# Joined normalization and first edge stage, edge attributes in the third edge stage, paired scales in the second

## The diff under test

Five things are done. The barriers on both sides of the normalization's end are taken out: SyncE and GpSimd wait instead for the gathered rows and for the stored blocks. `keys_late` and `needs` run before the first pair, no longer between pairs 1 and 8. The attribute loads and dot products move from pairs 3 to 6 of the first edge stage to pairs 3 to 10 of the third. In the second edge stage ScalarE copies the gather's indices (`e2_ring`), in place of VectorE, and a gather waits for the bias of the pair six back, no longer for the sums of the pair five back. The square root, reciprocal, scale and bias of that stage are done for two pairs at once, the scale straight from the gathered rows without the copy `enorm`; the join, the statistics and the sums are ordered anew, and the sums come one pair later.

```diff
--- before.py
+++ after.py
...
@@ -467,7 +474,8 @@
         R1 = phase("runs", NPAIR, "first second", SC)
         CL = phase("clear", 1, "zrow zeroed")
         Z1 = phase("last_runs", 1, "made close total last:16")
-        E2 = phase("edge", NPAIR, "ring joined bn mv std rs sc nb h", GP)
+        E2 = phase("edge", NPAIR, "ring joined bn mv h", GP)
+        D2 = phase("edge", NPAIR // 2, "std rs sc nb")
         R2 = phase("runs", NPAIR, "first second scaled", SW)
         Z2 = phase("last_runs", 1, "made close total last:16")
         GL = {n: [m * len(range(u, NGROUP, SLOTS)) for u in range(SLOTS)] for n, m in (("load", 16), ("scat", 16 * GROUP))}
@@ -537,7 +545,7 @@
 
             return ps[:, p.w * 512:p.w * 512 + 2 * P]
 
-        def sums_vector(v, between):
+        def sums_vector(v):
 
             def body(p):
                 v.wait_ge(E0["kt"].sem, E0["kt"].after(p.q + 1))
@@ -547,7 +555,6 @@
                     i = nc.vector.tensor_scalar(seq[:, p.w, c, :], turned_keys(p), src_f[:, bass.ds(p.q * 2 + c, 1)],
                                                 None, ALU.is_equal)
                 i.then_inc(E0["s"].sem, 1)
-                between(p)
                 v.wait_ge(E0["s"].sem, E0["s"].after(p.q + 1))
                 for c in range(2):
                     i = nc.vector.tensor_tensor_reduce(out=junk[:, c, :], in0=seq[:, p.w, c, :], in1=earlier[:, c, :],
@@ -927,7 +934,8 @@
             sp.wait_ge(S0["lde"].sem, S0["lde"].after(16 * 6))
             end_phase(sp, SP)
             ln_sync(sp, A0, x)
-            end_phase(sp, SP)
+            for u in range(SLOTS):
+                sp.wait_ge(P0["scat"][u].sem, P0["scat"][u].after(16 * len(range(u, NGROUP, SLOTS))))
 
             def load_target_rows(p):
                 if needed(p.q - RING + 1):
@@ -939,18 +947,7 @@
                 if p.u % 2 == 0:
                     sp.dma_start(t_xs[bass.ds((p.r * UNROLL + p.u) * (CW // 2), CW), 0:XW1].rearrange("(p k) f -> p k f", k=8),
                                  zrow).then_inc(S0["clear"].sem, 16)
-            for q in range(4):
-                load_target_rows(Pair(0, q))
-            for i in range(4):
-                for lo, hi in ((0, 112), (112, LASTP)):
-                    sp.dma_start(eas[i][lo:hi], ea[lo * T:hi * T, :].rearrange("(p t) d -> p t d", t=T)
-                                 [:, i * EH:(i + 1) * EH, :]).then_inc(AE["ld"][i].sem, 16)
-                n = min(max(LASTN - i * EH, 0), EH)
-                if n:
-                    lo = LASTP * T + i * EH
-                    sp.dma_start(eas[i][LASTP:P, 0:n, :], ea[lo:lo + n, :].rearrange("(p t) d -> p t d", p=1)) \
-                        .then_inc(AE["ld"][i].sem, 16)
-            for q in range(4, RING):
+            for q in range(RING):
                 load_target_rows(Pair(0, q))
             sp.wait_ge(C0["keys"].sem, C0["keys"].after(1))
             sp.dma_start(t_key.rearrange("(p t) -> p t", t=T), keyi[:, :]).then_inc(C0["kept"].sem, 16)
@@ -1043,6 +1040,17 @@
             for u in range(SLOTS):
                 sp.wait_ge(L2["stx"][u].sem, L2["stx"][u].after(16 * len(range(u, NB + 1, SLOTS))))
             end_phase(sp, SP)
+
+            sp.wait_ge(AE["v"].sem, AE["v"].after(1))
+            for i in range(4):
+                for lo, hi in ((0, 112), (112, LASTP)):
+                    sp.dma_start(eas[i][lo:hi], ea[lo * T:hi * T, :].rearrange("(p t) d -> p t d", t=T)
+                                 [:, i * EH:(i + 1) * EH, :]).then_inc(AE["ld"][i].sem, 16)
+                n = min(max(LASTN - i * EH, 0), EH)
+                if n:
+                    lo = LASTP * T + i * EH
+                    sp.dma_start(eas[i][LASTP:P, 0:n, :], ea[lo:lo + n, :].rearrange("(p t) d -> p t d", p=1)) \
+                        .then_inc(AE["ld"][i].sem, 16)
 
             def keep_runs3(p):
                 sp.wait_ge(R3["second"].sem, R3["second"].after(p.q + 1))
@@ -1144,7 +1152,8 @@
             gp.wait_ge(S0["ldk"].sem, S0["ldk"].after(16 * 6))
             gp.sem_inc(tick, 1)
             gather_ahead(gp)
-            end_phase(gp, PO)
+            gp.wait_ge(P0["written2"].sem, P0["written2"].after(NB + 1))
+            gp.sem_inc(tick, 1)
             sums_pool(gp)
             end_phase(gp, PO)
 
@@ -1356,27 +1365,8 @@
             link(nc.vector.reciprocal(dis[0][:, :], dis[0][:, :]))
             end_phase(v, VE)
             ln_vector(v, A0, dis[0])
-            end_phase(v, VE)
-
-            def attributes(i):
-
-                n = min(max(LASTN - i * EH, 0), EH)
-                v.wait_ge(AE["ld"][i].sem, AE["ld"][i].after(48 if n else 32))
-                nc.vector.tensor_tensor(prod[0:LASTP], eas[i][0:LASTP], aeb[0:LASTP, :].rearrange("p (a d) -> p a d", a=1)
-                                        .to_broadcast([LASTP, EH, DE]), ALU.mult).then_inc(AE["v"].sem, 1)
-                v.wait_ge(AE["v"].sem, AE["v"].after(4 * i + 1))
-                nc.vector.tensor_reduce(se[0:LASTP, i * EH:(i + 1) * EH], prod[0:LASTP], AX.X, ALU.add).then_inc(AE["v"].sem, 1)
-                v.wait_ge(AE["v"].sem, AE["v"].after(4 * i + 2))
-                if n:
-                    nc.vector.tensor_tensor(prod[96:P, 0:n], eas[i][96:P, 0:n], aeb[96:P, :]
-                                            .rearrange("p (a d) -> p a d", a=1).to_broadcast([P - 96, n, DE]), ALU.mult) \
-                        .then_inc(AE["v"].sem, 1)
-                    v.wait_ge(AE["v"].sem, AE["v"].after(4 * i + 3))
-                    nc.vector.tensor_reduce(se[96:P, i * EH:i * EH + n], prod[96:P, 0:n], AX.X, ALU.add) \
-                        .then_inc(AE["v"].sem, 1)
-                    v.wait_ge(AE["v"].sem, AE["v"].after(4 * i + 4))
-
-            late = [1]
+
+            late = [2]
 
             def chain(i):
 
@@ -1412,26 +1402,19 @@
                 chain(vec.memset(hcol[0][:, :], 1.0))
                 chain(vec.tensor_tensor_scan(normd[:, :], cont[:, :], hcol[0][:, :], 0.0, ALU.mult, ALU.add))
 
-            def e0_between(pair):
-                if isinstance(pair.q, int) and pair.q == 0:
-                    nc.vector.memset(se[:, :], 0.0)
-                    nc.vector.memset(cont[:, 0:1], 0.0)
-                    nc.vector.memset(keyend[:, T - 1:T], float(2 * NR))
-                    nc.vector.tensor_tensor(cont[:, 1:T], dst_f[:, 1:T], dst_f[:, 0:T - 1], ALU.is_equal) \
-                        .then_inc(C0["made"].sem, 1)
-                    v.wait_ge(C0["made"].sem, C0["made"].after(1))
-                    nc.vector.scalar_tensor_tensor(out=keyend[:, 0:T - 1], in0=cont[:, 1:T], scalar=float(2 * NR),
-                                                   in1=dst_f[:, 0:T - 1], op0=ALU.mult, op1=ALU.add)
-                if isinstance(pair.q, int) and pair.q == 1:
-                    keys_late()
-                if isinstance(pair.q, int) and pair.q == 8:
-                    needs()
-                if isinstance(pair.q, int) and 3 <= pair.q < 7:
-                    attributes(pair.q - 3)
+            nc.vector.memset(cont[:, 0:1], 0.0)
+            nc.vector.memset(keyend[:, T - 1:T], float(2 * NR))
+            nc.vector.tensor_tensor(cont[:, 1:T], dst_f[:, 1:T], dst_f[:, 0:T - 1], ALU.is_equal).then_inc(C0["made"].sem, 1)
+            v.wait_ge(C0["made"].sem, C0["made"].after(1))
+            nc.vector.scalar_tensor_tensor(out=keyend[:, 0:T - 1], in0=cont[:, 1:T], scalar=float(2 * NR),
+                                           in1=dst_f[:, 0:T - 1], op0=ALU.mult, op1=ALU.add).then_inc(C0["made"].sem, 1)
+            v.wait_ge(C0["made"].sem, C0["made"].after(2))
+            keys_late()
+            needs()
             nc.vector.tensor_tensor(aside.rearrange("p (q c) -> p q c", c=4),
                                     spare.rearrange("p (a c) -> p a c", a=1).to_broadcast([P, T // 4, 4]),
                                     src_f[:, 0:T].rearrange("p (q c) -> p q c", c=4), ALU.subtract)
-            sums_vector(v, e0_between)
+            sums_vector(v)
             v.wait_ge(C0["turned"].sem, C0["turned"].after(1))
             nc.vector.tensor_scalar(share[:, :], ps[:, 0:P], dst_f[:, T - 1:T], None, ALU.is_equal) \
                 .then_inc(C0["shared"].sem, 1)
@@ -1530,34 +1513,45 @@
             run_close_vector(v, Z1, last1[:, 0:D], D)
             end_phase(v, VE)
 
-            def e2_ring(p):
-                if needed(p.q - RING + 1):
-                    v.wait_ge(R2["second"].sem, R2["second"].after(p.q - RING + 1))
-                nc.vector.tensor_scalar(gidx[:, p.k, :], src_i[:, bass.ds(p.q * 2, 2)], 1.0, None, ALU.mult) \
-                    .then_inc(E2["ring"].sem, 1)
-
-            def e2_meanwhile(p):
-                nc.vector.tensor_scalar(enorm[:, p.w, :], gx[:, p.k, :, XW1 + D], 1.0, None, ALU.mult)
-
-            def e2_stats(p):
+            def e2_join(p):
                 v.wait_ge(E2["gath"][p.k].sem, E2["gath"][p.k].after(p.n * 32 + 32))
```

(98 more changed lines are left out.)

## The program it belongs to

```python
h = maximum(layernorm(x), 0);  x = x + L0(h)   # x + h + relu(agg(h) @ W.T + b), degree-normalized sums over edges
h = maximum(layernorm(x), 0);  x = x + L1(h)   # relu(h[src] @ W[edge_type] + b), summed by target
h = maximum(layernorm(x), 0);  x = x + L2(h)   # two GCN layers (128 -> 64), then a two-layer decoder
h = maximum(layernorm(x), 0);  x = x + L3(h, edge_attr_32)
# L3: e = leaky_relu(s_src[src] + edge_attr @ a_e + s_dst[dst]); softmax over the edges of a target; weighted sum
```

## Where the time went without the edit

| | time in the profile |
|---|---|
| normalization's last work on VectorE, first edge stage's first scatter (L530) | about 890 us, 927.7 us |
| first edge stage, last scatter (L530) begins | 1724.4 us |
| GpSimd in 1100 to 1200 us | 54 scatters, 82.75 us busy |
| 1600 to 1700 us | 53 scatters, 82.31 us busy |
| 1040 to 1100 us | 32 scatters, 49.06 us busy |
| 920 to 1020 us | 24 operations of GpSimd |
| second edge stage: joins of rows (L1544) begin | 3571.5 to 4175.1 us, 196 of them |
| VectorE, ScalarE, GpSimd busy in 3700 to 3800 us | 77.28, 56.79, 61.42 us |
| third edge stage: gathers (L690, t_y) begin | 5074.9 to 5634.4 us, 392 of them |
| VectorE, GpSimd busy in 5200 to 5300 us | 26.22, 66.88 us |

### Profiler output for the unedited kernel

How to read it: one execution, slowest core, us unless ns; L and a number is a source line. 1 busy time by engine, 2 the same in 40 slices (tenths; PEclk the granted TensorE clock), 3 DMA queues, 4 the chain that set the end, 5 groups by cost and what they waited for, 6 DMA issues and landing times. The chain is left out here.

```text
span 8176.0 us, 113351 instructions
## 1 busy us (share of the span) xinstructions
PE 3640.3 (45%) x18429; PEld 2728.5 (33%) x18429; DVE 5156.1 (63%) x20258; ACT 2884.6 (35%) x7124; POOL 5012.8 (61%) x4720
## 2 busy tenths in 40 slices
PE   7534366656667777730016665002783333332000
PEld 1111255546656666620015554001562122121000
DVE  7877787768877776767767666223672444445444
ACT  0444211147733333335556555000231444443222
POOL 0476488864456666656667751666776666664666
PEclk9665599988888898865558777556997555555555
DMA  6577687779932222246679996113894333332333
GB/s 264 182 242 237 168 148 138 140 188 291 291 94 77 77 77 77 77 116 173 171 232 350 329 306 227 45 44 114 310 329 140 85 86 86 86 86 69 121 115 103
DMA packets 1168522, 1326.52 MB, mean 162 GB/s; under 512 B 231275, under 2 KB 968789, under 8 KB 1157938
## 3 DMA queue, kind: packets, MB, share of 16 engines
q1 hardware_dynamic: 961680, 1002.76, 38.3%
q0 software_dynamic: 206768, 323.00, 16.7%
HBM read 706.30 MB, written 646.54 MB: 165 GB/s over the span
## 5 line engine op out<-in xcount | busy, mean ns | idle before, releaser
L690 POOL DMA_INDIRECT dense<-t_xs,ends x784 | 780.1, 995 | 568.1 <-issue 199.3
L1810 PE MATMUL ps<-dense,w 128*128 128x256 f32 x3136 | 823.1, 421 | 214.7 <-DVE dense L1519 192.4
L1810 PEld LDWEIGHTS ps<-dense,w 128*128 128x128 f32 x3136 | 648.2, 212 | 353.7 <-DVE dense L1519 180.8
L530 POOL DMA_INDIRECT t_src<-tot,sidx x392 | 625.9, 1597 | 188.1 <-issue 94.8
L1732 PE MATMUL ps<-oneh_c,oneh_p 128*128 128x395 f16 x1568 | 460.8, 431 | 384.7 <-DVE oneh_c L867 277.7
L690 POOL DMA_INDIRECT dense<-t_y,ends x392 | 373.6, 953 | 417.3 <-DVE ends L1612 300.4
L1184 POOL DMA_INDIRECT g<-out_rows,ends x392 | 374.7, 956 | 337.4 <-DVE dense L1682 214.5
L1519 DVE SCALAR_TENSOR_TENSOR dense<-xT 128x256 f32<-128x256 f32 x1568 | 544.4, 419 | 33.0 <-issue 19.0
L628 POOL DMA_INDIRECT out_rows<-dense,sidx x392 | 392.6, 1002 | 259.0 <-DVE dense L1714 137.5
L665 POOL DMA_INDIRECT t_yacc<-dense,gq x392 | 457.9, 1168 | 140.6 <-issue 112.0
L762 ACT ACTIVATE estd<-emv,epsc 128x2 f32<-128x2 f32 (+1 forms) x588 | 174.1, 296 | 946.1 <-DVE emv L745 564.4
(11 more groups left out here) (327 smaller groups left out, 12073.1 us busy)
## 6 DMA issues: line engine op xcount, KB each, us to landing
dense<-t_xs SPq DMA_DIRECT2D x78, 1320.0 KB
dense<-in_x SPq DMA_DIRECT2D x156, 640.0 KB
t_xs<-dense SPq DMA_DIRECT2D x98, 528.0 KB
t_xs<-hb SPq DMA_DIRECT2D x78, 660.0 KB
t_src<-dense SPq DMA_DIRECT2D x99, 512.0 KB, 6.3
t_sum<-dense SPq DMA_DIRECT2D x98, 512.0 KB
t_src<-dense SPq DMA_DIRECT2D x78, 640.0 KB
dense<-t_src SPq DMA_DIRECT2D x78, 640.0 KB
```

What stands on the lines that cost most here:

```text
L530: gp.indirect_dma_start(t_src, bass.IndirectOffsetOnAxis(ap=sidx[:, p.k, c:c + 1], axis=0), tot[:, p.k, c, :], None, compute_op=ALU.add).t ...
L690: gp.indirect_dma_start(rows[:, p.k, c, :], None, table, bass.IndirectOffsetOnAxis(ap=gidx[:, p.k, c:c + 1], axis=0)) \
L1810: i = nc.tensor.matmul(ps[:, o:o + 2 * P], w1[:, k, :], xm[:, p.w, k, :], start=(k == 0), stop=(k == R - 1))
```

## Measured

Change in run time: +0.62%.

The changed kernel took 8226.8 us, the one before 8181.84 us (medians of 23 runs each, side by side). The ratio is 1.0062, with a 95% interval of 1.0042 to 1.0083: about 0.6% slower. The profiled execution of it took 8287.73 us, 61 us over its median; that of before took 8177.49 us, near its own. A second profiled execution of the changed kernel had a span of 8255.4 us.

The account below looks back on a forecast made before the run. GpSimd was taken to set the first edge stage's pace and, at 2.5 us a pair, the second's floor; 50 + 75 - 30 = 95 us gained gave 8076 us, range 8035 to 8130.

Parts of the forecast that it names:

- First edge stage, 50 us gained: First edge stage: without attribute work on VectorE, 82 us hold 22 scatter pairs instead of 8.5, worth 50 us.
- Third edge stage, 30 us lost: Third edge stage: it receives 42.7 us of attribute work, part of which hides; about 30 us lost.
- the predicted 55 us: Third edge stage: eight pairs stretch to about 55 us with the attribute work.
- The 26 us set against it: Third edge stage: the time that would do for the same eight pairs, 26 us.
- Second edge stage, 75 us gained: Second edge stage: relieving VectorE shortens a pair to about 2.7 us, 0.38 x 196 = 75 us gained.
- the strongest way to the other side: Second edge stage becomes bound by gathers' landing, 43 us lost; third loses 45 us: 8209 us, no own chance given.
- 45 us for the third edge stage: Third edge stage: the loss assumed in the strongest way to the other side, 45 us.

## Looking back

### Why the prediction was wrong

The prediction was 8076 us (8035 to 8130), 95 us faster; the kernel became about 0.6% slower (8226.8 us beside 8181.84 us). The main cause is that the copy of the gather's indices moved from VectorE to ScalarE in the second edge stage, which cost 49 to 61 us there instead of helping to gain 75; a longer encoder stage, which the prediction had not counted, adds 53 to 69 us.

- **First edge stage, 50 us gained: right.** The reasoning was that VectorE's attribute work kept GpSimd from its pace of 3.74 us a pair. Without it 42 scatters were issued from 880 to 1010 us instead of 17, and the stage shortened from 796.7 to 744.2 us (749.3 in a second trace), 47 to 53 us. The idle time of GpSimd that ended with VectorE's indices fell from 45.7 us to at most 0.7 us. The missing barrier did not start the scatters earlier in the first trace (926.8 us, before 927.7 us); no run took one of these parts back alone.
- **Third edge stage, 30 us lost: right in kind, somewhat too high.** Its index copies span 574.1 and 581.4 us instead of 552.9: 21 to 28 us more. With the attribute loads and dot products left out they span 562.5 us instead of 579.1 to 579.7, and the stage's gathers 568.4 us instead of 588.0 to 590.6, so that work costs 17 to 22 us. The stretch that holds it came out at the predicted 55 us (the twelfth index copy starts 55.2 us after the first). The 26 us set against it fit no reading: before, the twelfth copy came at 18.0 us, and eight pairs at the stage's 2.82 us are 23 us. GpSimd made up part of the delay afterwards.
- **Second edge stage, 75 us gained: this step failed.** It was worked out from busy times: VectorE is relieved of some 0.5 us of work in a pair of 3.08 us, so the pair should take 2.7 us. VectorE's busy time did fall, from 2.40 to 1.96 us a pair. But the stage went from 603.6 to 675.0 us, 71 us lost, an error of about 146 us in this term. The main cause is the copy of the gather's indices, moved from VectorE to ScalarE. With the copy and its wait moved, in the old stage, the stage took 653.3 us instead of 604.7; with the copy alone put back, in the new stage, 614.4 us instead of 675.0 (one trace each). With the whole stage undone the kernel took 8321.16 us beside 8374.69 us (ratio 0.9941, 0.9904 to 0.9979). On ScalarE the copy stands in line behind the relus and scalings of earlier pairs, which wait for VectorE. One stop on VectorE thus stops ScalarE, and GpSimd runs out of indices: 11 waits of 5.5 us on average, up to 7.1 us, in 200 us where there had been 64 of 0.9 us. That chain is read from the timeline of the changed kernel, where VectorE's stop of 4.43 us is followed by one of 7.08 us on ScalarE and one of 6.66 us on GpSimd.
- The prediction had named half of this as the strongest way to the other side: copies queue behind ScalarE's work, so the stage becomes bound by the gathers' landing and a pair grows to 3.3 us, 8209 us in all. The queueing is what happened, the landing is not: VectorE waited for rows to land only 10.5 us in the whole stage (6.5 us before). The prediction gave the path too little weight, and its price was low: a pair took 675.0 / 196 = 3.44 us. That 8209 us lie near 8226.8 us is in part luck, since that sum also had 45 us for the third edge stage, which lost 21 to 28, and nothing for the encoder.
- **The encoder was not in the sum.** Its code is the same, and its relus span 898 and 914 us instead of 845.5. In the seven traces where the second edge stage was new or had its copy moved they took 877.7 to 916.7 us, in the three with the old stage 820.3 to 856.5 us. VectorE's idle time before the encoder's scaled output that the profile puts down to "remote" grew from 30.9 to 103.9 us in the second trace. In the first, SyncE waited for that output, which it stores before it issues later loads, for 321.3 us in 60 waits of up to 25.0 us, where it had been 234.6 us in 51 of up to 9.5 us. Why an earlier stage should do this stays open.

Stage by stage: -52 + 71 + 69 + 21 = +109 us, against +110 us between the two spans of the first traces. The medians differ by only 45 us: the profiled execution was a long one, 61 us over its kernel's median, so these sizes are those of a long execution.

What made VectorE stop is not settled. In these stretches its register and semaphore instructions took 0.70 us instead of 0.04; below, "slow" are those of over 0.6 us. Long rows of gathers are not the cause by themselves, since a memset of 0.54 us on GpSimd after each two gathers broke them up and left 134 slow instructions. A GpSimd without idle time is not, since the old stage with the same memset had up to 158 us without a gap of over 0.5 us, no slow instruction, and took 595.1 us. The place of the code does not explain it either: with 128 small operations put ahead of the stage's loop on VectorE and ScalarE it took 660.6 us and had 130. And the slow instructions alone do not set the length: with 18 of them (the old stage with the copy on ScalarE) it was 653.3 us, with 134 (the new stage with the memset) 626.5 us.

### What to carry to other kernels

An engine's mean busy time does not show whether it can take over a small operation that feeds another engine: what stands ahead of it in its order, and what that waits for, is the price. Look for the operation that hands out the next indices or buffers, and keep it at the head of the round of the engine where it queues behind the least; here the copy on VectorE cost 49 to 61 us less than on ScalarE. When a step is spread over two pairs, count as well what the last engine of the circle then waits for, and read the longest waits and not only their sum.

### What the runs showed of the hardware that was not expected

- In some stretches the register, semaphore and DMA-issuing instructions of several engines take 0.70 us each instead of about 0.04. In one stop of 7 us in the changed second edge stage (3763.8 to 3770.8 us) 13 of the 14 on VectorE, ScalarE and SyncE start as one of another engine ends, to within 0.05 us; in the whole stage 193 of 413 do, to within 0.06 us. The third edge stage of the kernel before had 279 such instructions on VectorE in 559.5 us, its second edge stage none.
- A memset of 0.54 us on GpSimd after each pair of gathers made two versions of a stage shorter: from 675.0 to 626.5 us, and from 604.7 to 595.1 us (one trace each, the last on another chip).
- The kernel before took 8374.69 us on one chip and 8181.78 us on another. In the four changed kernels traced on the slower chip the normalization alone took 691 to 701 us, in the two traced on the other 613 and 627 us.
